# Edge counts read from PSUM, 17-row value sums, an early stack and batched dense outputs in a graph attention kernel

**Profile.** One profiled execution on the slowest core, in us unless ns is written; L12 is line 12 of the kernel. 1 busy time (PEld: TensorE's weight loads), 2 busy tenths in 40 slices (PEclk: granted clock), 3 DMA queues, 4 the chain that ended last, 5 costly groups with the idle time before them and its releaser, 6 DMA issues. The chain is left out here.

```text
span 2028.2 us, 43512 instructions
## 1 busy us (share of the span) xinstructions
PE 1578.6 (78%) x8434; PEld 981.8 (48%) x8483; DVE 1452.6 (72%) x3799; ACT 1234.4 (61%) x3021; POOL 1066.2 (53%) x1371
## 2 busy tenths in 40 slices
PE   2677776799998998999999367777777777767763
PEld 0233332366555665666666245454554545545551
DVE  7999997644665663333356469888888888888876
ACT  6788886533554341222233378788887888878852
POOL 5654554522454440111154557777777777777750
PEclk9555555999999998999999689999999999999995
DMA  4000000211111213011144655545545545455430
GB/s 159 0 0 0 0 0 25 60 29 29 54 54 48 58 53 126 28 34 29 38 111 114 166 160 152 163 143 153 157 139 162 144 150 161 134 161 148 150 89 26
DMA packets 194698, 183.02 MB, mean 90 GB/s; under 512 B 73533, under 2 KB 166590, under 8 KB 194238
## 3 DMA queue, kind: packets, MB, share of 16 engines
q1 hardware_dynamic: 165054, 101.41, 17.2%
q0 software_dynamic: 29568, 80.78, 13.6%
HBM read 145.55 MB, written 32.87 MB: 88 GB/s over the span
## 5 line engine op out<-in xcount | busy, mean ns | idle before, releaser
L1695 POOL DMA_INDIRECT counts<-keys_values,a_index x596 | 599.9, 1007 | 190.9 <-issue 155.5
L982 PE MATMUL z_bank<-y_parts,counts 128*128 128x384 bf16 (+1 forms) x3658 | 641.9, 327 | 1.2 <-DVE y_parts L1342 0.6
L982 PEld LDWEIGHTS z_bank<-y_parts,counts 128*128 (+1 forms) x3658 | 358.4, 98 | 228.4 <-issue 4.8
L442 POOL TENSOR_TENSOR key_low_build<-iota_b_build,src_cols_build 128x768 bf16<-128x768 bf16 x102 | 155.3, 1523 | 148.4 <-DVE flat_build L522 128.8
L1741 ACT ACTIVATE counts<-score_bank,a_five 128x512 f32<-128x512 f32 x300 | 201.5, 672 | 28.6 <-PE score_bank L1879 20.4
L1748 ACT ACTIVATE counts<-counts,a_five 128x512 f32<-128x512 f32 x300 | 214.1, 714 | 7.3
L1858 PE MATMUL value_bank<-counts 128*128 128x512 f32 x400 | 216.7, 670 | 1.5 <-issue 0.2
L1840 PE MATMUL aq_bank<-counts 126*128 126x128 bf16 x616 | 61.7, 224 | 195.3 <-DVE counts L2038 177.7
L1233 DVE TENSOR_REDUCE z_sum<-z_bank 128x128 f32<-128x384 f32 x150 | 83.6, 557 | 175.2 <-PE z_bank L982 170.7
L1899 PEld LDWEIGHTS acc_bank<-counts 128*128 128x128 f32 x1232 | 173.3, 198 | 60.5 <-issue 45.1
L2063 DVE SCALAR_TENSOR_TENSOR counts<-counts 128x512 f32<-128x512 f32 x300 | 194.4, 685 | 7.8 <-ACT counts L1748 7.6
(11 more groups left out here) (216 smaller groups left out, 2774.0 us busy)
## 6 DMA issues: line engine op xcount, KB each, us to landing
counts<-group_rel_rows SPq DMA_DIRECT2D x26, 768.0 KB, 5.5
self_term<-s_out SPq DMA_DIRECT2D x150, 64.0 KB, 1.6
s_in<-self_term SPq DMA_DIRECT2D x150, 64.0 KB, 1.8
counts<-keys_values,a_index POOLq DMA_INDIRECT x596
residual<-x_in SPq DMA_DIRECT2D x75, 64.0 KB, 1.6
dense_counts<-counts SPq DMA_DIRECT2D x1, 4800.0 KB, 14.4
counts<-key_parts_turned SPq DMA_DIRECT2D x50, 96.0 KB
counts<-dense_counts SPq DMA_DIRECT2D x25, 192.0 KB
```

What stands on the lines that cost most here:

```text
L442: nc.gpsimd.tensor_tensor(square[:, g.slot(), :, :].rearrange("p (h c) n -> p h c n", h=2)[:, :, 0:BY_POOL, :], place.unsqueeze(1).unsquee ...
L982: return nc.tensor.matmul(bank(p, dt)[:, 0:width], counts[:, bass.ds(dt.value(P) + source * NA, P)], y3[(p - 1) % 2][:, source, 0:width], ...
L1695: nc.gpsimd.indirect_dma_start(rows_kv[:, j, c, :], None, v.kv, bass.IndirectOffsetOnAxis(column, 0)).then_inc(gathered[j], 16)
```

**Timings so far.**

| | before |
|---|---|
| median of 3 runs | 2029.87 us |
| profiled execution, its own time | 2030.24 us |
| its span | 2028.2 us |
| mean granted TensorE clock | 0.874 |
| PE busy | 1578.6 us (78%) |
| VectorE (DVE) busy | 1452.6 us (72%) |
| ScalarE (ACT) busy | 1234.4 us (61%) |
| GpSimd (POOL) busy | 1066.2 us (53%) |
| from 1192 to 1968 us: GpSimd busy, without its issuing | 592.4 of 776 us |
| from 1968 to 2028.2 us: VectorE busy | 39.42 of 60.2 us |
| from 1162 to 1192 us: VectorE busy | 10.91 of 30 us |

**Task.**

```python
Q = (x @ Wq + bq).reshape(n, H, DH)
K = (x @ Wk + bk).reshape(n, H, DH)
V = (x @ Wv + bv).reshape(n, H, DH)
score = jnp.sum(K[src] * Q[dst], axis=-1) / np.sqrt(DH)
score = jnp.exp(jnp.clip(score, -5.0, 5.0))
wV = jax.ops.segment_sum(V[src] * score[..., None], dst, num_segments=n)
z = jax.ops.segment_sum(score, dst, num_segments=n)
attn = (wV / (z[..., None] + 0.001)).reshape(n, D)
h = layer_norm(x + attn, gamma1, beta1)
h = h + jax.nn.relu(layer_norm(h, gamma2, beta2) @ Wo + bo)
```

**Patch.** VectorE's weighing reads the counts of edges from a PSUM bank instead of SBUF. PE puts them there by a product with an identity in bf16: 512 columns for a tile's eight wide units, and then 256 columns for its four side units, in the same bank. The bank comes free because the value sums now take 17 rows a head (16 features and the weight) instead of 32: seven heads stand in one bank, and the eighth, with all heads' side columns, in a second. The stack of queries for the dense scores is loaded during the last dense pass, into parts of the count matrix that are no longer read, instead of at the start of the attention; loads of edge columns are cut to what is used and moved behind others. Last, the six dense tiles are put out in two batches of three, one VectorE instruction over three tiles where it can be, and loads and stores of three tiles at once; before, each passed alone through the same chain as a group.

```diff
+        v.query_stack = counts[:, STACK_AT * NA:NT * NA].rearrange("p (h n) -> p h n", n=NA)[:, :, 0:DN]
...
+            def load_stack():
+
+                sp.wait_ge(dense_st, 16)
+                (nth(S_IN, 6, Num(DT - 1)) + 1).count(sp, z_ready)
+                for d in range(DT - 2, DT):
+                    Num(d).landed(sp, qT_st)
+                for b in range(H):
+                    part = b // PARTS
+                    sp.dma_start(v.query_stack[b * DH:b * DH + DH, :, :], query_rows_turned[part * DH:part * DH + DH, :, :]).then_inc(stack_ld, 16)
...
+                    if p == 6 and not by_edge and dt.k is None and dt.c == DT + PEELED:
+                        load_stack()
...
+    HC = DH + 1
+    HS, ALONE = P + HC, H - 1
...
-    FIRST_AT = GS * (NT + 1) - 1
-    TILE_AT = tuple(FIRST_AT + 2 * n for n in (0, 1, 3, 4, 5, 6))
-    LAST_AT = FIRST_AT + 4
+    LAST_AT = GS * NG + 1
+    BATCH = DT // 2
...
+    TILES_AT = SUMS_AT + 2
...
+        def batches(s, lag):
+
+            return [b for b in range(2) if s.k is None and s.c - TILES_AT - b == lag]
...
             load_queries(Num(0), first_bases)
+            sp.dma_start(rel_cols[:, SKIP * GC:NC], v.rel_cols[:, SKIP * GC:NC]).then_inc(cols_ld, 16)
             load_tile(Num(0))
-            load_stack()
+            sp.dma_start(src_cols[:, SKIP * GC:NC], t["src_cols"][:, SKIP * GC:NC]).then_inc(src_ld, 16)
+            regs = bases(0)
+            turn(Num(0), regs, 0)
             sp.dma_start(wo[:, :], t["L3_gnn_Wo"]).then_inc(w_ld, 16)
             sp.dma_start(bo[:, :], t["L3_gnn_bo"].rearrange("(a n) -> a n", a=1)).then_inc(w_ld, 16)
             sp.dma_start(gamma1[:, :], t["L3_gnn_gamma1"].partition_broadcast(P)).then_inc(w_ld, 16)
             sp.dma_start(beta1[:, :], t["L3_gnn_beta1"].partition_broadcast(P)).then_inc(w_ld, 16)
             sp.dma_start(gamma2[:, :], t["L3_gnn_gamma2"].rearrange("(p a) -> p a", a=1)).then_inc(w_ld, 16)
             sp.dma_start(beta2[:, :], t["L3_gnn_beta2"].rearrange("(p a) -> p a", a=1)).then_inc(w_ld, 16)
-            regs = bases(0)
-            for i in range(2):
-                turn(Num(i), regs, i)
+            turn(Num(1), regs, 1)
...
+            load_h(Num(NG - 1), row[3])
+            sp.wait_ge(scored, NT * UNITS)
+            for b in range(2):
+                first = b * BATCH * P
+                sp.dma_start(h_all[b], v.h[first:first + BATCH * P, :].rearrange("(t p) d -> p t d", p=P)).then_inc(tiles_ld, 16)
+                sp.dma_start(x_all[b], v.x[2][first:first + BATCH * P, :].rearrange("(t p) d -> p t d", p=P)).then_inc(tiles_ld, 16)
+            store(Num(NG - 3), row[1])
+            load_x(Num(NG - 1), row[3])
+
+            def store_batch(b):
+                sp.wait_ge(tiles_res, b + 1)
+                sp.dma_start(t["out"][b * BATCH * P:b * BATCH * P + BATCH * P, :].rearrange("(t p) d -> p t d", p=P),
+                             x_all[b]).then_inc(tiles_st, 16)
+
+            store_batch(0)
+            store(Num(NG - 2), row[2])
+            store_batch(1)
+            store(Num(NG - 1), row[3])
+            sp.wait_ge(tiles_st, 32)
+            sp.wait_ge(out_st, NG * 16 + 16)
...
                 if s.k is None and s.c == SUMS_AT:
                     act.wait_ge(valued, NT * UNITS)
-                    for b in range(3):
-                        nc.scalar.activation(head_sums[:, b, :], value_bank[b][:, :], ACT.Copy).then_inc(sums_ready, 1)
-                for i in tiles_at(s, -1):
+                    for b in range(2):
+                        nc.scalar.activation(head_sums[b], value_bank[b][:, :], ACT.Copy).then_inc(sums_ready, 1)
+                if s.k is None and s.c == SUMS_AT + 1:
                     act.wait_ge(sums_turned, 1)
-                    if i >= 2:
-                        (nth_tile(i - 2) + 1).count(act, h1_ready)
-                    sums = tile_bank(i).rearrange("p (h c) -> p h c", h=H)
-                    nc.scalar.activation(tile_total[:, i % 2, 0:D].rearrange("p (h d) -> p h d", h=H), sums[:, :, 0:DH], ACT.Copy)
-                    nc.scalar.activation(tile_total[:, i % 2, D:TW], sums[:, :, DH:DH + 1].rearrange("p h a -> p (h a)"),
-                                         ACT.Copy).then_inc(total_ready, 1)
+                    for i in range(DT):
+                        sums = tile_bank(i)[:, 0:ALONE * HC].rearrange("p (h c) -> p h c", c=HC)
+                        nc.scalar.activation(tile_total[:, i, 0:ALONE * DH].rearrange("p (h d) -> p h d", d=DH), sums[:, :, 0:DH], ACT.Copy)
+                        nc.scalar.activation(tile_total[:, i, D:D + ALONE], sums[:, :, DH:HC].rearrange("p h a -> p (h a)"), ACT.Copy)
+                        first = i // 2 * HC
+                        alone = tile_bank(DT + i % 2)[:, first:first + HC]
+                        nc.scalar.activation(tile_total[:, i, ALONE * DH:D], alone[:, 0:DH], ACT.Copy)
+                        nc.scalar.activation(tile_total[:, i, D + ALONE:TW], alone[:, DH:HC], ACT.Copy).then_inc(tiles_summed, 1)
 
...
                 last = g.k is None and g.c == NT - 1
-                if h < H:
-                    ins = nc.tensor.matmul(value_bank[h // 4][:, :], values[:, g.slot() * 2 + h // 4, h % 4 * P:h % 4 * P + P],
-                                           weighted[:, u.slot(PR), :], start=False, stop=last and h % 4 == 3)
+                def placed(i, third=None):
+
+                    start = i * P if third is None else ALONE * HS - third * HC
+                    return values[:, g.slot(), start:start + P]
+
+                def half(n):
+
+                    return weighted[u.slot(PR)][:, n * SIDE:n * SIDE + SIDE]
+
+                if h < ALONE:
+                    ins = nc.tensor.matmul(value_bank[0][:, :], placed(h), weighted[u.slot(PR)], start=False, stop=last and h == ALONE - 1)
+                elif h == ALONE:
+                    for n in range(2):
+                        ins = nc.tensor.matmul(value_bank[1][:, SIDE:2 * SIDE], placed(h, n), half(n), start=False, stop=False)
                 else:
                     for n, i in enumerate(pair_of_heads(h)):
-                        ins = nc.tensor.matmul(value_bank[2][:, i // 4 * SIDE:i // 4 * SIDE + SIDE],
-                                               values[:, g.slot() * 2 + i // 4, i % 4 * P:i % 4 * P + P],
-                                               weighted[:, u.slot(PR), n * SIDE:n * SIDE + SIDE], start=False, stop=last and i == H - 1)
+                        at = SIDE if i == ALONE else 0
+                        ins = nc.tensor.matmul(value_bank[1][:, at:at + SIDE], placed(i, 2 if i == ALONE else None), half(n),
+                                               start=False, stop=last and i == ALONE)
                 ins.then_inc(valued, 1)
+
+            def lay_counts(g, side):
+
+                if not tile(g):
+                    return
+                if side:
+                    unit(g, H).count(pe, weighed)
+                    ins = nc.tensor.matmul(counts_bank[:, 0:SIDE], ident_b, tile_counts[:, g.slot(), WIDE:DN], start=True, stop=True)
+                else:
+                    if g.k is None and g.c == 0:
+                        pe.wait_ge(blank_ready, 3)
+                    tile_landed(pe, g)
+                    unit(g, 0).count(pe, weighed)
+                    ins = nc.tensor.matmul(counts_bank[:, 0:WIDE], ident_b, tile_counts[:, g.slot(), 0:WIDE], start=True, stop=True)
+                ins.then_inc(laid, 1)
 
...
                 spread(s + QUERIES_AHEAD, g + (j + QUERIES_AHEAD) // GS, (j + QUERIES_AHEAD) % GS)
+                if j in (1, GS - 1):
+                    lay_counts(g, j == GS - 1)
...
-                    pe.wait_ge(sums_ready, 3)
-                    for i in range(DT):
-                        for b in range(2):
-                            side = b * SIDE + (i - WIDE_TILES) * P
-                            of_tile = head_sums[:, b, i * P:i * P + P] if i < WIDE_TILES else head_sums[:, 2, side:side + P]
-                            ins = nc.tensor.transpose(tile_bank(i)[:, b * P:b * P + P], of_tile, v.ident[:, :])
+                    pe.wait_ge(sums_ready, 2)
+                    for i in range(DT + 2):
+                        ins = nc.tensor.transpose(tile_bank(i), head_sums[i // 4][:, i % 4 * P:i % 4 * P + P], v.ident[:, :])
                     ins.then_inc(sums_turned, 1)
...
+                for b in batches(s, 3):
+                    pe.wait_ge(tiles_n2T, b + 1)
+                    for i in range(BATCH):
+                        c_now = batch_bank(value_bank[b])[:, i, :]
+                        nc.tensor.matmul(c_now, n2T_all[:, i, :], wo[:, :], start=True, stop=False)
+                        ins = nc.tensor.matmul(c_now, ones_row[:, :], bo[:, :], start=False, stop=True)
+                    ins.then_inc(tiles_c, 1)
+                for b in batches(s, 2):
+                    pe.wait_ge(tiles_n2, b + 1)
+                    pe.wait_ge(tiles_n2T, b)
```

(52 more changed lines are left out.)

**Effect.**

| | before | after |
|---|---|---|
| median (4 runs each) | 2030.86 us | 1980.06 us |
| range | 2029.45 to 2033.16 | 1978.04 to 1980.73 |
| profiled execution, its own time | 2030.24 us | 1978.04 us |
| its span | 2028.2 us | 1976.0 us |
| mean granted TensorE clock | 0.874 | 0.881 |

What follows compares the result with a forecast made beforehand. The prediction took GpSimd's indirect gathers to set the pace of the attention's edge loop. Loop 20, tail 16 and start 6 us sum to 42 us saved, so 1988 us, with 1974 to 2010 us expected.

Steps and rivals of the forecast that it cites:

- Main cause: Edge loop: weighing with counts in PSUM costs VectorE the same time and stops holding up GpSimd's gathers, 1008 ns each.
- The loop's term: Edge loop: gathers' mean excess of 68 ns gives 40 us over some 148 steps, counted as 20 us saved.
- The costs that were ruled out: Edge loop: weighing no longer, identity matmuls no new wait; against it, counts-bank waits of 100 us, 2088 us (slower: 0.04).
- The tail's term: After the loop: two batches and one last group replace seven outputs, 56.7 us becoming about 40, 16 us less.
- The start's term: Attention's start: second group's rows land 9 us sooner without the stack's loads ahead, 3 taken back in dense pass: 6 us.

**Why the prediction was right in direction and short in size.**

**Main cause, as foreseen.** The dense weighing read both its operands from SBUF, and GpSimd's indirect gathers, which set the pace of the edge loop, were held up by it. With the counts in PSUM the mean gather fell from 1008 to 947 ns and a step of four gathers from 5.247 to 5.007 us; the loop lost 36.8 of the 52.2 us by which the profiled span fell. With the operand alone put back into SBUF, the kernel took 2013.41 us, 33.4 us more than with the whole change, and its gathers took 1008 ns again. With counts in SBUF as f32 instead of bf16 it took 2014.05 us, so the types play no part.

**The loop's term was halved without reason.** The forecast worked out 40 us from the mean excess of 68 ns and then counted 20, on the ground that VectorE's normalising steps also hold gathers up and that late gathers would wait more often. Measured were 36.8 us. This is the step that failed. In the kernel before, the gathers between 1250 and 1900 us took 30.9 us beyond 0.946 us each, and 29.7 of it lay in gathers that began under a weighing; after the change, with the norms as they were, only 5 of 520 gathers took over 1.0 us. The traces say why: each of the 108 gathers of the kernel before that took over 1.0 us ended 0.82 to 0.83 us after the instruction with two SBUF operands under which it began (the forecast had read 0.2 us, from the end of a pair of weighings), and a gather that nothing holds takes 0.95 us. So it can lose up to 0.68 + 0.82 - 0.95 = 0.55 us under a weighing (the longest of before took 1.46 us), but only up to 0.16 to 0.22 us under one of the norms' 128 x 128 instructions, which take 0.29 to 0.35 us (the longest of after took 1.07 us, under a 128 x 128 comparison), and only if it begins together with it. The timeline of the kernel after shows one of its three longest gathers:

```profile
1308.97 0.29 DVE L2076 TENSOR_TENSOR counts<-counts,a_gamma 128x128 f32<-128x128 f32 x1
1309.07 1.01 POOL L1709 DMA_INDIRECT counts<-keys_values,a_index  x1 [0.30 <-issue]
```

The gather begins 0.10 us into the norm's multiplication and ends at 1310.08 us, 0.82 us after it: 0.06 us lost. Nor did late gathers eat the gain: GpSimd's idle time per gather stayed 0.305 us.

**The costs that were ruled out stayed out.** The weighing takes VectorE 679 ns with counts in PSUM and took 684 with counts in SBUF, as this group of the kernel before, 1250 to 1900 us, has it:

```profile
L2063 DVE SCALAR_TENSOR_TENSOR counts<-counts 128x512 f32<-128x512 f32 x248 | 159.9, 684 | 0.4 <-ACT counts L1748 0.3
```

The identity products and the single counts bank, whose waits would have brought 2088 us, cost nothing in the loop: with the lays kept and only the operand put back, a step takes 5.244 us, as before the change (5.247).

**The tail's term was near.** 16 us were forecast for two batches and a last group in place of seven outputs; 12.95 were measured. With one tile a batch the tail took 7.1 us more, so that much comes from putting out three tiles at a time; the rest was not isolated. What was missed is on PE: the three products with the bias stand in the chain of a batch, and VectorE waited 3.58 us for the first batch. With the bias laid two steps earlier (and the stack spread, see below) the tail took 46.2 us instead of 51.3.

**The start's term was mis-sized.** 9 us were to be saved by fewer loads ahead of the first groups, and 3 paid for issuing the stack in the last dense pass. Saved were 11.0, paid 8.6: eight pieces issued in one go put the next tiles' small loads and stores behind them, and PE stood for 9 us. With the stack's loads put back into the attention the kernel took 1981.42 us, the same within the runs' spread, so the early stack as made gives nothing: in that kernel's trace the 25th gather, from which the loop is counted, comes at 1185.63 us, in the whole change's at 1185.28 and before at 1187.73, so nearly all of the 2.4 us that the start gained came from the order of the other loads. Spread in pairs over the pass it took 1971.05 us.

Together: 20 + 16 + 6 = 42 us were forecast; the medians differ by 50.8 us and the profiled spans by 52.2. In the spans the loop gave 16.8 us more than counted, start and tail 6.6 less, so the errors offset each other in part.

**What to carry to other kernels.**

Where GpSimd issues indirect DMAs back to back and sets the pace, look for VectorE instructions with both operands in SBUF that are long against 0.13 us (the 0.95 us of a free gather less the 0.82 us that one needs after a hold), and let one operand come from PSUM if PE has the time for an identity product: here that took 6% off the mean gather, at no cost to VectorE. When the mean duration of the limiting instruction has an excess, add it up by what ran when each long one began (here 29.7 of 30.9 us were the weighing's) and count what the change removes, instead of halving it out of caution. Loads that are issued early should be cut and spread between the small loads of the stage that they pass through; in one go they only moved their cost there.

**What the runs showed of the hardware that was not expected.**

- Who begins first decides. A gather that is running when a VectorE instruction with two SBUF operands begins is not held (85 gathers in the kernel before, none over 0.95 us), and hardly holds that instruction either (185 weighings that began while a gather ran, none over 0.71 us); one that begins under it ends 0.82 us after the instruction's end (0.82 to 0.83 us for all 108 that took over 1.0 us).
- Cutting such an instruction into short ones that run back to back does not help: with eight quarters of 282 ns, 1.70 us in all, single gathers took 2.5 us and the mean stayed 1008 ns. Setting the two weighings apart did help, to 972 ns. In the kernel before, all 51 gathers that began under the first of two long ones slipped in between them; between the quarters 27 of the 69 that took over 1.0 us did, and 42 waited for the last quarter. Why stays open; it was not tried.
- The durations of VectorE instructions that run back to back don't add up: eight quarters of 282 ns take 1.70 us and not 2.26, and two weighings of 0.68 us take 1.28, because the next one begins before the one ahead has ended.
- A lower clock followed a stop of PE. With the stack issued in one go, PE idled 9.0 us up to 1082.20 us, and the mean granted clock from 1080 to 1100 us was 0.85, so part of it at 1.2 GHz; with the stack spread it was 1.00, all of it at 2.4 GHz. What this costs beyond the stop itself was not measured: the dense pass ended 8.6 us later in all.
